# The first batch's norm moved into the last attention step, and two bias products as one rounded pass

## What was changed

The norm of the first batch (gate product, sum, statistics, scaling) and the first three of these for two tiles of the second batch are issued by the vector engine inside the last attention step; x and the gate rows are loaded then, into rooms that hold raw weights, rope table and turned rows before. The block after the attention has only the rest of the second batch. The gates are written three times into strips of 32 columns, transposed together, and rounded to a high and a low part beside each other, as are the two bias tables; so each bias product becomes one fp32r matmul over 96 or 48 rows (high x high, low x high, high x low for the third bias; high and low for the first two). The gate rows of the next norm are loaded later, into the room of the gathered rows.

```diff
-    def dve_gate(self, dve, b):
+    def dve_gate(self, dve, tiles):
 
         self.gate.ready(dve)
-        for t in range(b * TT, (b + 1) * TT):
-            dve.tensor_tensor(self.xn[:, t, :], self.g.y[:, t, :], self.gate.out[:, 0, b, :], ALU.mult)\
+        for t in tiles:
+            dve.tensor_tensor(self.xn[:, t, :], self.g.y[:, t, :], self.gate.out[:, 0, t // TT, :], ALU.mult)\
                .then_inc(self.gated, 1)
 
-    def dve_sum(self, dve, b):
+    def dve_sum(self, dve, tiles):
 
         g = self.g
-        for t in range(b * TT, (b + 1) * TT):
+        for t in tiles:
             if self.x_in is not None:
                 dve.wait_ge(self.x_in[t], 16)
             dve.wait_ge(self.gated, t + 1)
...
-        self.raw = sb("raw", [P, self.RAW, 512])
+        self.raw = g.x[:, 0:self.RAW, :]
         self.wq = [sb(f"wq_{p}", [P, REP, KT, HD0], F32R) for p in ("hi", "lo")]
         self.wk = [sb(f"wk_{p}", [P, KT, HD0], F32R) for p in ("hi", "lo")]
         self.wv = [sb(f"wv_{p}", [P, KT, 2 * HD0], F32R) for p in ("hi", "lo")]
-        self.table = sb("table", [P, 2, T])
...
-        plain = sb("plain", [P, 2, T])
+        plain = g.x[:, RAW + 2:RAW + 4, :]
         by_cos = sb("by_cos", [P, T])
         by_sin = sb("by_sin", [P, T])
-        turned = sb("turned", [P, 2, T])
+        turned = g.gate1_room
...
+            sync.wait_ge(s_["split"], len(weights))
+            sync.wait_ge(s_["qk_done"], STEPS * (REP + 1))
+            norm.gate.load(sync)
+            norm.load(sync)
...
+            norm.act_root(act, 0)
...
+            def gate_rows(t):
+                dve.wait_ge(*evacuated(("OUT", STEPS - B + t // TT, t % TT)))
+                norm.dve_gate(dve, (t,))
+
+            def add_rows(t):
+                norm.dve_sum(dve, (t,))
+
+            def count_rows(t):
+                dve.wait_ge(norm.summed, t + 1)
+                norm.dve_stat(dve, t)
+
+            link = Chain(dve, norm.chain)
+            ready = deque()
+            for t in range(TT + 2):
+                ready += [(part, t - n) for n, part in enumerate((gate_rows, add_rows, count_rows)) if 0 <= t - n < TT]
             for _, part, op in late(ops, lags):
-                if part != "out" or op[2] == op[3]:
-                    run[part](op)
+                if part == "out" and op[2] != op[3]:
+                    continue
+                run[part](op)
+                if op[1] != STEPS - 1:
+                    continue
+                if part == "max" and op[2] >= 2:
+                    for _ in range(min(2, len(ready))):
+                        piece, t = ready.popleft()
+                        piece(t)
+                if part == "add" and op[2] < 2:
+                    ready += [(piece, TT + op[2]) for piece in (gate_rows, add_rows, count_rows)]
+                if part == "add" and op[2] == 1:
+                    while ready:
+                        piece, t = ready.popleft()
+                        piece(t)
+                    norm.dve_variance(dve, link, 0)
+                if part == "out" and op[2] == TT - 1:
+                    norm.dve_normal(dve, link, 0)
+            norm.linked = link.n
 
 
...
-        dve.memset(g.gates[:, :, E0:EX], 1.0).then_inc(self.known, 1)
-        dve.tensor_tensor(g.gates[:, :, 0:E0], self.p[:, :, :], self.kept[:, :, :], ALU.mult).then_inc(self.known, 1)
+        link(dve.memset(g.gates[:, :, :, :], 0.0))
+        dve.memset(g.gates[:, :, :, E0:EX], 1.0).then_inc(self.known, 1)
+        for r in range(3):
+            last = dve.tensor_tensor(g.gates[:, :, r, 0:E0], self.p[:, :, :], self.kept[:, :, :], ALU.mult)
+        last.then_inc(self.known, 1)
+
+
+GATE_ROWS = 32
...
-        own_rows = sb("own_rows", [E0, 2 * INTER])
-        owners = sb("owners", [E0, 2, GROUP])
-        b3_rows = sb("b3", [EX, D])
+        own_raw = prod[0:OWN_ROWS, M - 1, 0, 0:2 * INTER]
+        own_rows = sb("own_rows", [OWN_ROWS, 2 * INTER], F32R)
+        owners = sb("owners", [OWN_ROWS, 2, GROUP], F32R)
+        own_lows = slice(OWN_LOW, OWN_ROWS)
+        b3_raw = prod[0:3 * GATE_ROWS, M - 1, B - 1, :]
+        b3_rows = sb("b3", [3 * GATE_ROWS, D], F32R)
+        b3_lows = slice(2 * GATE_ROWS, 3 * GATE_ROWS)
         turned = g.gate1_room[:, :, :].rearrange("p a n -> p (a n)")
-        gates_t = turned[0:EX, :]
+        gates_t = sb("gates_t", [3 * GATE_ROWS, NT * P], F32R)
+        gate_lows = slice(GATE_ROWS, 2 * GATE_ROWS)
         xs, xt = g.xs, turned[:, :].rearrange("p (a k n) -> p a k n", a=2, k=KT)
...
-        norm.gate = GateRows(nc, g, "rows1", gate0_dram, (1,), sb("rows1", [P, 1, B, D]))
+        norm.gate = GateRows(nc, g, "rows1", gate0_dram, (1,), g.xs[:, 0:B, :].unsqueeze(1))
...
+            sync.wait_ge(s_["x_turned"], STEPS0)
+            norm.gate.load(sync)
...
+            pool.wait_ge(s_["small_in"], 48)
+            pool.tensor_copy(own_rows[:, :], own_raw).then_inc(s_["own_hi"], 1)
+            pool.wait_ge(s_["own_hi"], 1)
+            pool.tensor_tensor(own_rows[own_lows, :], prod[own_lows, M - 1, 0, 0:2 * INTER], own_rows[own_lows, :].bitcast(F32),
+                               ALU.subtract).then_inc(s_["own_lo"], 1)
+            pool.wait_ge(s_["own_lo"], 1)
+            pool.wait_ge(s_["small_in"], 48)
+            pool.tensor_copy(b3_rows[:, :], b3_raw).then_inc(s_["b3_hi"], 1)
+            pool.wait_ge(s_["b3_hi"], 1)
+            pool.tensor_tensor(b3_rows[b3_lows, :], prod[b3_lows, M - 1, B - 1, :], b3_rows[b3_lows, :].bitcast(F32),
+                               ALU.subtract).then_inc(s_["b3_lo"], 1)
+            pool.wait_ge(s_["b3_lo"], 1)
             pool.wait_ge(g.cleared, 2 * STEPS0 * 16)
...
-                pool.tensor_copy(owners[:, s % 2, :], slots.is_owner[:, s:s + 1].to_broadcast([E0, GROUP]))\
+                pool.tensor_copy(owners[:, s % 2, :], slots.is_owner[:, s:s + 1].to_broadcast([OWN_ROWS, GROUP]))\
...
-                mm = pe.transpose(g.bank[5 + t // TT][0:EX, (t % TT) * P:(t % TT + 1) * P], g.gates[:, t, :],
-                                  g.ident[:, :])
+                mm = pe.transpose(g.bank[5 + t // TT][0:3 * GATE_ROWS, (t % TT) * P:(t % TT + 1) * P],
+                                  g.gates[:, t, :, :].rearrange("p r e -> p (r e)"), g.ident[:, :])
...
-                dve.tensor_copy(gates_t[:, n * TT * P:(n + 1) * TT * P], g.bank[5 + n][0:EX, :])\
-                   .then_inc(s_["turned_sb"], 1)
+                dve.tensor_copy(gates_t[:, n * T:(n + 1) * T], g.bank[5 + n][0:3 * GATE_ROWS, :])\
+                   .then_inc(s_["turned_hi"], 1)
+            for n in range(2):
+                dve.wait_ge(s_["turned_hi"], n + 1)
+                cols = slice(n * T, (n + 1) * T)
+                dve.tensor_tensor(gates_t[gate_lows, cols], g.bank[5 + n][gate_lows, :], gates_t[gate_lows, cols].bitcast(F32),
+                                  ALU.subtract).then_inc(s_["turned_sb"], 1)
+            dve.wait_ge(s_["own_lo"], 1)
             product(2)
+            dve.wait_ge(s_["b3_lo"], 1)
             product(3)
 
...
+            norm = router.norm = norm1
+            norm.hf = g.hf
+            norm.parts = [g.hf[:, :, b * T:(b + 1) * T] for b in range(B)]
...
-                sync.wait_ge(g.stored, 16)
-                rows.load(sync)
-                norm.load(sync)
...
-                norm.act(act)
+                norm.act_affine(act, 0)
+                norm.act_root(act, 1)
+                norm.act_affine(act, 1)
...
-                norm.dve_stats(dve)
+                link = Chain(dve, norm.chain, norm.linked)
+                tiles = range(TT + 2, NT)
+                norm.dve_gate(dve, tiles)
+                norm.dve_sum(dve, tiles)
+                for t in tiles:
+                    dve.wait_ge(norm.summed, t + 1)
+                    norm.dve_stat(dve, t)
+                norm.dve_variance(dve, link, 1)
+                norm.dve_normal(dve, link, 1)
```

More of the change, by code:

```diff
@@ L7 @@
+from collections import deque
 from contextlib import ExitStack
@@ L288, in dve_stats @@
             if self.gate is not None:
-                self.dve_gate(dve, b)
-                self.dve_sum(dve, b)
+                self.dve_gate(dve, range(b * TT, (b + 1) * TT))
+                self.dve_sum(dve, range(b * TT, (b + 1) * TT))
             for t in range(b * TT, (b + 1) * TT):
@@ L457, in __init__ @@
         self.wv = [sb(f"wv_{p}", [P, KT, 2 * HD0], F32R) for p in ("hi", "lo")]
-        self.table = sb("table", [P, 2, T])
+        self.table = g.x[:, self.RAW:self.RAW + 2, :]
         self.srcs, self.rope = (chunks[0], chunks[1], wv_chunks[0], wv_chunks[1]), rope
@@ L480, in low, with layer0_attention @@
         pool.tensor_tensor(lo, src, hi.bitcast(F32), ALU.subtract).then_inc(self.split, 1)
-def layer0_attention(nc, g, begun, chunks, wv_chunks, rows_in):
+def layer0_attention(nc, g, begun, norm, chunks, wv_chunks, rows_in):
     with ExitStack() as ctx:
@@ L934, in route_tables @@
```

(45 more changed lines are left out.)

## The computation

```python
# first attention: 32 query and 8 key/value heads of 128, rotary, causal
x = x + ga * _L0_attn_ref(h, wq, wk, wv, wo)
h = _layernorm(x, axis=-1) * (1 + cb) + sb
...
logits = xt @ router_w + router_b            # 16 experts
scores = softmax(logits) + router_bias       # best 2 of the best 2 groups -> gate
...
for each expert e:
    h = silu(xt @ w1 + b1) * (xt @ w2 + b2)
    y = y + gate[:, e] * (h @ w3 + b3)
z = silu(xt @ sw1 + sb1) * (xt @ sw2 + sb2) @ sw3 + sb3
x = x + gb * (y + z)
```

## Where the time went without the edit

| | us |
|---|---|
| median of 3 runs | 1536.19 (1532.34 to 1536.63) |
| profiled execution, device time | 1531.75 |
| its span in the profile | 1530.0 |
| TensorE matmuls busy | 1347.6 (88%) |
| vector engine busy | 882.0 (58%) |
| scalar engine busy | 794.4 (52%) |
| GpSimd busy | 493.3 (32%) |

### Its profile

How to read it: one execution, slowest core, us unless ns; L and a number is a source line. 1 busy time by engine, 2 the same in 40 slices (tenths; PEclk the granted TensorE clock), 3 DMA queues, 4 the chain that set the end, 5 groups by cost and what they waited for, 6 DMA issues and landing times. The chain is left out here.

```text
span 1530.0 us, 22452 instructions
## 1 busy us (share of the span) xinstructions
PE 1347.6 (88%) x7500; PEld 1004.6 (66%) x7500; DVE 882.0 (58%) x2375; ACT 794.4 (52%) x1796; POOL 493.3 (32%) x483
## 2 busy tenths in 40 slices
PE   4799999999999998999998489999919979998888
PEld 2678778877788777887876364566517734443676
DVE  5666666666666666666664453011186376675564
ACT  3476766766767667676665231222214157666431
POOL 1552432533424425243240004111248212212450
PEclk9899999999999999999998769999959999999999
DMA  7110100100101001014200265354341000000301
GB/s 261 56 55 15 42 22 1 52 26 15 49 1 49 28 8 55 1 42 151 90 1 1 106 257 232 131 186 151 126 135 51 14 8 9 1 1 2 131 14 42
DMA packets 53620, 100.18 MB, mean 65 GB/s; under 512 B 7390, under 2 KB 15854, under 8 KB 53508
## 3 DMA queue, kind: packets, MB, share of 16 engines
q1 hardware_dynamic: 47667, 81.91, 15.9%
q0 software_dynamic: 5120, 16.78, 3.0%
q10 hardware_dynamic: 720, 0.06, 0.0%
HBM read 75.64 MB, written 23.09 MB: 65 GB/s over the span
## 5 line engine op out<-in xcount | busy, mean ns | idle before, releaser
L598 POOL TENSOR_TENSOR a_turned<-a_by_cos,a_by_sin 128x512 f32<-128x512 f32 x80 | 103.0, 1287 | 406.8 <-DVE a_by_sin L780 406.8
L738 ACT ACTIVATE a_probs<-a_probs,a_negmax 128x128 f32<-128x128 f32 (+3 forms) x256 | 143.1, 559 | 126.3 <-DVE a_negmax L797 125.1
L797 DVE CUSTOM_DVE_ANT_0 a_probs<-banks,shade 128x128 f32<-128x128 f32 (+3 forms) x256 | 124.5, 486 | 72.9 <-PE banks L101 69.4
L1766 DVE CUSTOM_DVE_ANT_0 banks<-banks,shade 128x128 f32<-128x128 f32 (+3 forms) x256 | 117.2, 526 | 58.4 <-PE banks L1640 58.4
L746 ACT ACTIVATE a_probs<-a_probs,a_rsum 128x128 f32<-128x128 f32 (+3 forms) x256 | 140.8, 550 | 0.0
L813 DVE TENSOR_TENSOR a_pt_lo<-banks,a_pt_hi 128x512 fp32r<-128x512 f32 x160 | 105.3, 682 | 35.4 <-ACT a_pt_hi L753 34.7
L99 PE MATMUL banks<-a_wo_hi,a_o_hi 128*128 128x512 f32 x256 | 107.7, 421 | 15.0 <-issue 15.0
L780 DVE TENSOR_TENSOR a_by_sin<-a_plain,a_table 64x512 f32<-64x512 f32 x160 | 119.2, 745 | 2.2
L604 POOL TENSOR_TENSOR a_qk_lo<-a_turned,a_qk_hi 128x512 fp32r<-128x512 f32 x80 | 105.5, 1322 | 25.1 <-ACT a_qk_hi L723 25.1
L807 DVE RECIPROCAL a_rsum<-a_rowsum 128x1 f32<-128x1 f32 x256 | 42.0, 164 | 121.3 <-ACT a_probs L738 118.1
L1711 ACT ACTIVATE a_probs<-banks 128x512 f32<-128x512 f32 (+1 forms) x192 | 83.9, 537 | 48.3 <-PE banks L1651 48.2
(11 more groups left out here) (324 smaller groups left out, 3353.9 us busy)
## 6 DMA issues: line engine op xcount, KB each, us to landing
a_raw<-in_chunks SPq DMA_DIRECT2D x72, 256.0 KB, 2.6
rows_in<-a_nought SPq DMA_DIRECT2D x64, 128.0 KB, 1.8
w<-in_w SPq DMA_DIRECT2D x16, 512.0 KB, 8.9
xs<-rows_in SPq DMA_DIRECT2D x32, 256.0 KB, 2.6
rows_out<-e_prod POOLq DMA_DIRECT2D x32, 256.0 KB, 2.6
wmod_first<-in_wmod SPq DMA_DIRECT2D x24, 256.0 KB, 8.8
k<-in_l_chunks SPq DMA_DIRECT2D x20, 256.0 KB, 5.1
w<-in_w SPq DMA_DIRECT2D x16, 256.0 KB, 9.2
```

What stands on the lines that cost most here:

```text
L598: pool.tensor_tensor(turned[:, n % 2, :], by_cos[:, :], by_sin[:, :], ALU.add).then_inc(s_["roped"], 1)
L738: act.activation(p_, p_, ACT.Exp, scale=-1.0, bias=negmax[:, n % ring:n % ring + 1], accum_out=rowsum[:, n % ring:n % ring + 1]).then_inc( ...
L797: dve.tensor_tensor_reduce(out=probs[:, unit % 2, h, 0:w], in0=score_banks[n % 3][:, 0:w], in1=g.shade[:, TT * P - w:], scale=-1.0, scalar ...
L1766: dve.tensor_tensor_reduce(out=unmasked, in0=unmasked, in1=g.shade[:, TT * P - w:], scale=-1.0, scalar=-NEG, op0=ALU.add, op1=ALU.min, acc ...
```

## Forecast, written ahead of the run

TensorE was taken to bound the shared part and the loop (19.83 of 20 us), and vector work to delay it in the turn. Terms: -14.5 - 5 - 10 + 3 = -26.5, making 1509.7 us; predicted 1510, range 1500 to 1519.

## On the chip

The edit saved 1.7% of the run time.

The kernel after takes 1507.64 us (median of 4 runs, 1506.07 to 1509.07) against 1534.26 us (4 runs) for the kernel before on the same chip: a ratio of 0.9829, 95% interval 0.9809 to 0.9848, or 26.6 us less. Measured a second time, beside the experiments, it was 1510.2 against 1533.11 us, a ratio of 0.9854 (0.9826 to 0.9882).

What follows compares the result with a forecast made beforehand.

Steps and rivals of the forecast that it cites:

- The turn: From first attention to experts: TensorE begins transposes and router products near 868, ends near 890 instead of 904; 14.5 us off.
- The cost in the last attention step: Last attention step: six tiles of norm pieces, about 11 us of vector time, mostly in idle time; 3 us charged.
- The third biases: Shared part: eight bias matmuls of 512 columns go from fp32 to rounded on a full TensorE; 5 us off.
- The low halves on engines with slack: Shared part: extra copies and subtractions for the low halves fall on engines with slack; no cost charged.
- The groups' loop: Loop over 32 groups, TensorE full: the owners' bias product goes from 0.43 to 0.11 us a group; 10 us off.
- The strongest way to the other side: Last attention step: pieces stretch each softmax chain, TensorE's clock stays low into the router; 1540 us; chance of slower 0.02.

Runs made afterwards that it cites:

- two tiles back: The kernel after, with gate product, sum and statistics of the second batch's first two tiles run in the block behind the attention again; 1504.64 us, ratio 0.9819.

## Looking back

### Why the prediction was right, and which of its terms were not

The change made the kernel 26.6 us faster (1534.26 to 1507.64; 22.9 us in a second measurement), and the larger part of that comes from the two bias products, not from the norm. With the rounded products alone, and the norm loaded and computed behind the attention as before, the kernel took 1516.1 us, 17.0 under the kernel before. (By the stretches of the profile the two products make 17.6 us, from which 0.7 go for preparing the gates' copies and 1.9 for a load that now comes late. Against that, the attention's end was 2.3 us shorter in that kernel, for no reason that the change gives.) Loading x and the gate rows ahead, in the last attention step, brought it to 1512.4; the last part of the attention and the turn to the experts' block together went from 137.1 to 133.0 us. Moving the norm's work as well left these two at 132.8 us, that is, it gained nothing there. With six of the moved pieces run behind the attention again they took 126.5, so the moved work was worth 6.5 us where it stood spread out.

The predicted 26.5 us off were close to the measured 26.6 partly by luck: the stretches that the change touches shortened by 21.9 us in the profile (20.7 in the second one), and some 3 more came in the last 385 us, where no code changed. Within the sum, 3.7 us too little for the attention and 3.1 us too little for the third biases nearly cancelled.

- **The turn, predicted at 14.5 us off: right, 13.9.** The reasoning was that TensorE needs no vector work at the block's start and has the second batch's covered. It started its transposes at once, and then waited 3.4 us for the router's table, where 1.5 were allowed. But the gain was put down to the moved work. With only the loads of x and gate rows moved, the first gate product starts 2.0 us behind the attention's last addition instead of 6.75, and the turn is 34.4 us instead of 39.7: 5.3 of the 13.9 are the loads.
- **The cost in the last attention step, predicted at 3 us: mis-sized, 6.7.** The step that failed is that most of the moved vector work falls in idle time. The first batch's pieces between the maxima, with its scaling, did about that: without the other six the step took 101.0 us, against 100.2 before and 97.9 to 98.6 in two kernels that had no pieces in it. The six of the second batch's first two tiles aren't spread: two follow a maximum, and four are emptied in one go once that batch's second addition is done, ahead of the low half of the probabilities that TensorE needs next. TensorE stood for 4.13 us, then its granted clock was down to 1.2 GHz for most of the next 10 us (0.55 in the window 850 to 860, after an idle spell). With only these six pieces moved back behind the attention, TensorE stood 1.01 us there, the clock stayed at 1.00, and the step was 5.9 us shorter. (That kernel took 1504.6 us, but its runs reach from 1500.7 to 1509.1, so the saving is read from the profile.) The clock's share is not sharp: in the kernel before, without any of these pieces, it was also down to 0.66 from 850 to 855.
- **The third biases, predicted at 5 us off: mis-sized, 8.1.** They are eight tiles, each 1.0 us shorter; the stretch from the first of them to the first store is 8.4 us shorter. The term held only the shorter matmul, 0.63 us a tile. The product before also had 18-row weights between 128-row ones, and at each change TensorE's weight loads had 0.76 us of idle ahead of them instead of 0.24. With fp32 kept and the rows padded to 96, a tile took 2.58 us instead of 2.96, and rounded 1.95. The Trainium skill, "TensorEngine Tiling (Array Packing)", section "Key Properties", says "Mode switching requires drain". The trace would fit that, with about 0.2 us for each of the two changes in a tile; that weights of 18 rows set another mode is not shown by any run here.
- **The low halves on engines with slack: not quite.** The memset of the gates' rows and their three copies, made on the vector engine, delay the product that counts the rows of each expert, for which TensorE idles 0.99 us; the stretch is 0.7 us longer.
- **The groups' loop, predicted at 10 us off: right, 9.2.** Groups are 3.93 us apart instead of 4.25, the first store to the last took 116.4 us instead of 125.6, and with the owner masks and bias rows kept in fp32 on the same 48 rows it is back at 125.6 us. TensorE is full there before and after, so its saving is the kernel's.
- **Missed altogether: the next norm's gate rows.** Their 512 KB, once loaded early, now run beside the last stores of the loop; the gathers start 5.7 us after the last store instead of 3.6. With the load held until the stores had landed, it was 4.0 (the kernel's time, 1508.4 us, does not show the difference). Stores and load are issued by different engines, which does not keep them apart: the Trainium skill, "DMA: Bandwidth & Descriptors", section "Issuing engines are not separate DMA queues", says that all such transfers run on the same 16 engines and interleave. The trace agrees: 1.7 of the 2.1 us went when the load no longer ran beside the stores.

The strongest way to the other side was that the pieces stretch each softmax chain of the step and the clock falls for the rest of the attention and into the router, to 1540 us. A stretched step and a fallen clock did come, but 5.9 of the 6.7 us that the step lost went with the six crowded pieces and not with those between the maxima.

### What to carry to other kernels

When an in-order engine takes on work from a later stage, spread it so that no more than one or two pieces stand ahead of anything that TensorE waits for: here six pieces close together cost 5.9 us and all the others 0.8 to 3.2, since TensorE stood behind the six and its clock was low afterwards. Try the early loads by themselves first; here they gave 4.1 us, and the work moved with them added nothing until the six crowded pieces were taken out, which gave 6.5 more in the profile. On a full TensorE look at the idle time ahead of its weight loads: here a product with 18 rows between full ones cost more than its columns, and padding it to 96 rows took 0.38 us a tile away. A load moved late to free a room should be held until the stores that others wait for have landed; here that gave back 1.7 us of the wait.

### What the runs showed that I had not expected

- Going from 128 rows of weights to 18 and back cost some 0.4 us a tile; to 96 rows and back, nothing. 48 rows aren't spared: the weight load of the owners' product has 0.76 us of idle ahead of it with 16 rows before and with 48 after, so the loop may still hold this cost. That wasn't tried. A weight load in the loop, of the kernel before:

```profile
1040.29 0.29 PEld L1184 LDWEIGHTS banks<-e_own_rows,e_owners 16*128 16x128 f32 x2 [0.76 <-issue]
```

The same of the kernel after:

```profile
1039.50 0.18 PEld L1252 LDWEIGHTS banks<-e_own_rows,e_owners 48*128 48x128 f32 x1 [0.76 <-issue]
```

- Executions of one kernel lay up to 8.4 us apart (1500.72 to 1509.1 for the kernel with two tiles back), while the stretch from the third biases to the first store was 28.51 to 28.53 us in all six profiles of kernels with rounded products. Effects of 2 us were to be read only in such stretches.
